# Query and key tiles of the next batch normalised and split on GpSimd, transposed in fp16, and lookup picks placed elsewhere

### What is the reference?

```python
def attn(x, w_qkv, b_qkv, q_ln_w, k_ln_w, w_out, b_out):
    q, k, v = split(x @ w_qkv + b_qkv, 3)
    q = q * rsqrt(mean(q*q) + 1e-6) * q_ln_w
    k = k * rsqrt(mean(k*k) + 1e-6) * k_ln_w
    probs = softmax(where(causal, q @ k.T / 4, min))     # per head
    return (probs @ v) @ w_out + b_out
def ffn(x, lut, gate_idx, up_idx, down_idx):
    h = silu(x @ lut[gate_idx].T) * (x @ lut[up_idx].T)
    return h @ lut[down_idx].T
x = x + attn(layernorm(x), ...)
x = x + ffn(layernorm(x), ...)
```

### What was edited?

Four things are done. In the bodies, GpSimd normalises q and k of a tile and splits the result into two fp16 parts in `qkh`; in the prologue VectorE does so. TensorE transposes the two parts with eight fp16 transposes, and ScalarE copies the bank of 128x1024 fp16 out in one instruction, where VectorE's subtraction `parts` fell. The 48 picks of a body are moved: none in most of periods 4 to 19, two in each period from 20 on. In the prologue x is asked for in four pieces, the index loads wait until x and the weights have landed, and the memset of `ks` is written as fp32 pairs and placed before the roots of the rows.

```diff
@@ -18,6 +19,7 @@
 LEAST = -3.0e38
 LIFT = 256.0
 STEP = 4096.0
+STEP_PAIR = struct.unpack("<f", struct.pack("<ee", STEP, STEP))[0]
 
 
 class Tally:
@@ -151,7 +153,9 @@
 
     def lut_steps(p):
 
-        return 2 if p % NPER in (3, NPER - 2) else 1
+        if p >= FIRST_X + 2 * RT:
+            return 2
+        return {0: 2, 1: 1, 2: 1, 3: 2, FIRST_X: 1, FIRST_X + 2 * RT - 1: 1}.get(p, 0)
 
     assert sum(lut_steps(p) for p in range(NP)) == NLUT * LUTB
 
@@ -403,7 +410,8 @@
         @block.sync
         def _(sp):
             n = Tally(sp)
-            sp.dma_start(xin[:, :, :], x_rows[0]).then_inc(x_in, 16)
+            for i in range(RT // 2):
+                sp.dma_start(xin[:, 2 * i:2 * i + 2, :], x_rows[0][:, 2 * i:2 * i + 2, :]).then_inc(x_first[i], 16)
             sp.dma_start(bias_row[:, 0:3 * D], b_qkv.partition_broadcast(3)).then_inc(bias_in, 16)
             sp.dma_start(bias_row[:, 3 * D:], b_out.partition_broadcast(3)).then_inc(bias_in, 16)
             sp.dma_start(w_stage, w_qkv.rearrange("(k p) n -> p k n", p=P)).then_inc(weights_in, 16)
@@ -553,17 +561,34 @@
             def roots_of_qk(t):
 
                 pool.wait_ge(ss_ready, n(ss_ready))
-                nc.gpsimd.tensor_scalar(sse[:, t % 2, :], ss[:, t % 2, :], D * 1e-6, None, ALU.add).then_inc(pool_self, 1)
+                nc.gpsimd.tensor_scalar(sse[:, t % 2, :], ss[:, t % 2, :], D * 1e-6, 1.0 / (D * LIFT * LIFT), ALU.add,
+                                        ALU.mult).then_inc(pool_self, 1)
                 pool.wait_ge(pool_self, n(pool_self))
                 nc.gpsimd.tensor_tensor(rs[:, t % 2, :], sse[:, t % 2, :], minus_half[:, 0:2],
                                         ALU.pow).then_inc(rs_ready, 1)
+
+            def qk_norm(t):
+
+                pool.drain()
+                pool.wait_ge(rs_ready, n(rs_ready))
+                for i in range(2):
+                    last = nc.gpsimd.tensor_scalar(qkn[:, i * D:(i + 1) * D], qkraw[:, t % 2, i * D:(i + 1) * D],
+                                                   rs[:, t % 2, i:i + 1], None, ALU.mult)
+                last.then_inc(pool_self, 1)
+                pool.wait_ge(pool_self, n(pool_self))
+                nc.gpsimd.tensor_tensor(qkn[:, D:], qkn[:, D:], lnw[:, 0:D], ALU.mult).then_inc(pool_self, 1)
+                pool.wait_ge(pool_self, n(pool_self))
+                nc.gpsimd.tensor_copy(qkh[:, t % 2, 0, :], qkn[:, :]).then_inc(pool_self, 1)
+                pool.wait_ge(pool_self, n(pool_self))
+                nc.gpsimd.tensor_tensor(qkh[:, t % 2, 1, :], qkn[:, :], qkh[:, t % 2, 0, :],
+                                        ALU.subtract).then_inc(qkn_ready, 1)
 
             pool.sem_inc(pool_self, -3)
             nc.gpsimd.memset(vaug[:, :, :, :].rearrange("p t h c -> p (t h c)"), 0.0).then_inc(pool_self, 1)
             pool.wait_ge(pool_self, n(pool_self))
             nc.gpsimd.memset(vaug[:, :, :, HD:HD + 1], 1.0).then_inc(vaug_made, 1)
+            nc.gpsimd.memset(ks_all[:, :, :, :].rearrange("p g h s -> p (g h s)").bitcast(F32), STEP_PAIR).then_inc(steps_made, 1)
             roots_of_rows(RT)
-            nc.gpsimd.memset(ks_all[:, :, :, :].rearrange("p g h s -> p (g h s)"), STEP).then_inc(steps_made, 1)
             for kind, t in STEPS:
                 if kind == "QK":
                     roots_of_qk(t)
@@ -578,6 +603,8 @@
                     for job in jobs[p]:
                         if job[0] == "QK":
                             roots_of_qk(job[1])
+                        elif job[0] == "R":
+                            qk_norm(job[1])
                         elif job[0] == "S":
                             roots_of_rows(TC)
                     if nxt and p == max(STATS_AT_PERIOD):
@@ -631,13 +658,17 @@
             def t_part(t):
                 act.wait_ge(misc_act, n(misc_act))
                 k, m = banks.of("T", t)
-                nc.scalar.copy(parts[:, 0, :, t * P:(t + 1) * P],
-                               m.rearrange("p (a r) -> p a r", a=4)).then_inc(p1_ready, 1)
+                nc.scalar.copy(parts[:, :, :, t * P:(t + 1) * P],
+                               m.bitcast(F16).rearrange("p (i a r) -> p i a r", i=2, a=4)).then_inc(bank_free[k], 1)
+                if t % 2 == 1:
+                    act.drain().then_inc(parts_ready, 1)
 
             banks = Banks()
 
 
             full = (OC - 1) * P
+            act.wait_ge(x_first[RT // 2 - 1], 16)
+            act.wait_ge(weights_in, 16)
             for i, src in enumerate((gate_idx, up_idx)):
                 act.dma_start(idx_gu[:, i, 0:OC - 1, :], src[0:full, :].rearrange("(c p) d -> p c d", p=P)).then_inc(idx_in, 16)
                 act.dma_start(idx_gu[0:LAST, i, OC - 1, :], src[full:, :]).then_inc(idx_in, 16)
@@ -654,6 +685,7 @@
                     qk_part(t)
                 elif kind == "T":
                     t_part(t)
+                    act.drain().then_inc(qkh_read, 1)
             act.wait_ge(wout_in, 16)
             nc.scalar.copy(woh[:, :, :], wout_stage).then_inc(w_hi, 1)
 
@@ -809,9 +841,11 @@
 
                 return nc.vector.tensor_scalar(to, row, mv[:, t, 0:1], rstd[:, t:t + 1], ALU.subtract, ALU.mult)
 
-            def batch_stats(i):
-
-                if i == 0:
+            def batch_stats(i, first=False):
+
+                if first:
+                    dve.wait_ge(x_first[i], 16)
+                elif i == 0:
                     dve.wait_ge(x_in, n(x_in, 16))
                 for t in (2 * i, 2 * i + 1):
                     nc.vector.bn_stats(stats[:, t, :], xin[:, t, :])
@@ -828,12 +862,17 @@
 
             def qk_norm(t):
 
+                own()
                 dve.wait_ge(rs_ready, n(rs_ready))
-                nc.vector.tensor_scalar(qkn[:, 0:D], qkraw[:, t % 2, 0:D], rs[:, t % 2, 0:1], float(D ** 0.5) * LIFT,
-                                        ALU.mult, ALU.mult)
+                nc.vector.tensor_scalar(qkn[:, 0:D], qkraw[:, t % 2, 0:D], rs[:, t % 2, 0:1], None, ALU.mult)
                 nc.vector.scalar_tensor_tensor(
                     out=qkn[:, D:], in0=qkraw[:, t % 2, D:], scalar=rs[:, t % 2, 1:2], in1=lnw[:, 0:D],
-                    op0=ALU.mult, op1=ALU.mult).then_inc(qkn_ready, 1)
+                    op0=ALU.mult, op1=ALU.mult)
+                own()
+                nc.vector.tensor_copy(qkh[:, t % 2, 0, :], qkn[:, :])
+                own()
+                nc.vector.tensor_tensor(qkh[:, t % 2, 1, :], qkn[:, :], qkh[:, t % 2, 0, :],
+                                        ALU.subtract).then_inc(qkn_ready, 1)
 
             def x_part(t):
                 dve.wait_ge(high_ready, n(high_ready))
@@ -841,15 +880,6 @@
                 cols = slice(t % TC * P, (t % TC + 1) * P)
                 nc.vector.tensor_tensor(xTl[:, t // TC, :, cols], m[:, 0:D].rearrange("p (k r) -> p k r", k=KD),
                                         xTh[:, t // TC, :, cols].bitcast(F32), ALU.subtract).then_inc(bank_free[k], 1)
-
-            def t_part(t):
-                dve.wait_ge(p1_ready, n(p1_ready))
-                k, m = banks.of("T", t)
-                cols = slice(t * P, (t + 1) * P)
-                nc.vector.tensor_tensor(parts[:, 1, :, cols], m.rearrange("p (a r) -> p a r", a=4),
-                                        parts[:, 0, :, cols], ALU.subtract).then_inc(bank_free[k], 1)
-                if t % 2 == 1:
-                    signal(parts_ready)
 
             def fill_part(group, f, par):
 
@@ -887,7 +917,7 @@
 
             dve.sem_inc(xn_free, 2)
             for i in range(RT // 2):
-                batch_stats(i)
+                batch_stats(i, True)
             dve.wait_ge(bias_in, 16 * 2)
             nc.vector.tensor_copy(bias_cut[:, 0, :], bias_row[:, :])
             own()
@@ -912,7 +942,7 @@
             nc.vector.tensor_scalar(escale[:, :], wpow[:, :], 1.0 / (LIFT * LIFT * float(HD ** 0.5)), None,
                                     ALU.mult).then_inc(scale_ready, 1)
             own()
-            nc.vector.tensor_scalar(lnw[:, 0:D], lnw[:, 0:D], winv[:, 0:1], float(D ** 0.5) * LIFT, ALU.mult, ALU.mult)
+            nc.vector.tensor_scalar(lnw[:, 0:D], lnw[:, 0:D], winv[:, 0:1], None, ALU.mult)
             own()
             dve.wait_ge(w_hi, n(w_hi))
             nc.vector.tensor_tensor(wql[:, :, :], w_stage, wqh[:, :, :].bitcast(F32), ALU.subtract).then_inc(w_cut, 1)
@@ -1031,9 +1061,6 @@
                     for job in jobs[p]:
                         job_part(job)
                     fill_parts(2 * p + 1)
-                    for job in jobs[p]:
-                        if job[0] == "R":
-                            qk_norm(job[1])
                     if nxt:
                         for i in STATS_AT_PERIOD.get(p, ()):
                             batch_stats(i)
@@ -1147,10 +1174,11 @@
                 project("QK", t)
 
             def transpose_qk(t):
-                m = take("T", t)
+                m = take("T", t).bitcast(F16).rearrange("p (i a r) -> p i a r", i=2, a=4)
```

(17 more changed lines are left out.)

### What did one profiled run look like?

How to read it: one execution, slowest core, us unless ns; L and a number is a source line. 1 busy time by engine, 2 the same in 40 slices (tenths; PEclk the granted TensorE clock), 3 DMA queues, 4 the chain that set the end, 5 groups by cost and what they waited for, 6 DMA issues and landing times.

```text
span 979.2 us, 20068 instructions
## 1 busy us (share of the span) xinstructions
PE 775.6 (79%) x7366; PEld 484.8 (50%) x7366; DVE 740.4 (76%) x2227; ACT 485.7 (50%) x750; POOL 242.3 (25%) x237
## 2 busy tenths in 40 slices
PE   0734678787887878785888877798779899999998
PEld 0520444343454434343444434454335687888887
DVE  8528787889978788994888799768883466667675
ACT  1450366666655666663575666467788112121111
POOL 6220043435424433542343434300000000000000
PEclk9965599999999999998898999989999799999999
DMA  5032200002230000324001012230001011111100
GB/s 184 22 102 60 77 2 24 22 23 89 75 110 12 23 23 29 90 69 111 12 2 44 24 55 82 70 79 2 2 14 46 31 45 43 43 43 43 42 25 21
DMA packets 52999, 46.89 MB, mean 48 GB/s; under 512 B 7494, under 2 KB 46249, under 8 KB 52908
## 3 DMA queue, kind: packets, MB, share of 16 engines
q1 hardware_dynamic: 51196, 43.57, 14.8%
q10 hardware_dynamic: 1712, 2.11, 0.6%
HBM read 28.61 MB, written 16.78 MB: 46 GB/s over the span
## 4 chain that ended last, share of the span: by engine, by line
DVE 43%; PE 41%; ACT 7%; issue 5%; PEld 1%; POOL 0%; ACTq 0%; DVEq 0%; DMA 0%; PEldq 0%; SPq 0%; POOLq 0%
DVE maxj L864 14%; PE sc L1375 10%; DVE mfull L868 10%; PE ov L1327 6%; PE mx L1164 4%; DVE picked L1046 4%; PE sc L1191 3%; PE mx L1393 3%; ACT probs L725 3%; PE ms L1139 2%; DVE parts L849 2%; PE mx L1139 2%; PE ms L1164 2%; DVE xnT L1079 1%; PE sc L1186 1%
## 5 line engine op out<-in xcount | busy, mean ns | idle before, releaser
L725 ACT ACTIVATE probs<-sc,escale 128x1024 f32<-128x1024 f32 x320 | 321.9, 1032 | 122.7 <-PE sc L1191 113.0
L589 POOL TENSOR_TENSOR wlook<-wlook,picked 128x484 f32 (+1 forms) x144 | 177.3, 1237 | 296.9 <-DVE picked L1046 296.5
L864 DVE CUSTOM_DVE_ANT_0 maxj<-mx,causal 128x128 bf16<-128x128 f32 (+3 forms) x344 | 152.7, 484 | 18.1 <-PE mx L1164 9.9
L1327 PE MATMUL ov<-probs,vaug 128*32 128x256 f32 (+1 forms) x2560 | 165.7, 378 | 0.0
L1164 PE MATMUL mx<-ks,qs 48*128 48x512 f16 (+3 forms) x518 | 120.1, 351 | 49.9 <-DVE mdiag L864 23.6
L868 DVE TENSOR_REDUCE mfull<-mx 128x1 f32<-128x512 f32 x174 | 115.2, 684 | 32.6 <-PE mx L1164 20.4
L1191 PE MATMUL sc<-qs,ks 50*128 50x256 f16 (+1 forms) x1280 | 121.9, 269 | 18.5 <-issue 9.9
L1327 PEld LDWEIGHTS ov<-probs,vaug 128*32 128x32 f32 x2560 | 68.7, 112 | 69.9 <-issue 40.6
L1164 PE MATMUL ms<-ks,qs 48*128 48x512 f16 (+3 forms) x250 | 78.3, 355 | 25.8 <-DVE mdiag L864 10.3
L864 DVE CUSTOM_DVE_ANT_0 maxj<-ms,causal 128x384 bf16<-128x384 f32 (+3 forms) x168 | 77.5, 489 | 25.2 <-PE mx L1164 20.8
L551 POOL TENSOR_TENSOR rstd<-var,minus_half 128x4 f32<-128x4 f32 (+1 forms) x12 | 16.4, 1370 | 319.0 <-DVE var L806 319.0
(11 more groups left out here) (208 smaller groups left out, 1440.6 us busy)
## 6 DMA issues: line engine op xcount, KB each, us to landing
parts_scratch<-parts SPq DMA_DIRECT2D x16, 512.0 KB, 3.2
qs<-parts_scratch SPq DMA_DIRECT2D x96, 64.0 KB, 2.3
ks<-parts_scratch SPq DMA_DIRECT2D x96, 64.0 KB, 2.3
xin<-in_L_attn_x_dram SPq DMA_DIRECT2D x4, 1024.0 KB, 7.2
xres<-in_L_attn_x_dram SPq DMA_DIRECT2D x32, 128.0 KB, 2.2
x_scratch<-x2t SPq DMA_DIRECT2D x32, 128.0 KB, 1.7
xin<-x_scratch SPq DMA_DIRECT2D x8, 512.0 KB, 3.9
out_dram<-x2t SPq DMA_DIRECT2D x32, 128.0 KB, 1.7
```

Source lines behind the costliest of these rows:

```text
L589: nc.gpsimd.tensor_tensor(w, w, picked[:, step % 2, 0:LW], ALU.add).then_inc(picked_free, 1)
L725: nc.scalar.activation(probs[:, u % NPROBS, :, 0:w], sc[:, u % 2, :, 0:w], ACT.Exp, scale=escale[:, 0:1]).then_inc(exp_done, 1)
L864: last = nc.vector.tensor_tensor_reduce(out=maxj[:, k, col:col + w], in0=src, in1=causal[:, BANK - w:], scale=1.0, scalar=LEAST, op0=ALU.a ...
L1327: last = nc.tensor.matmul(ov[32 * h:32 * (h + 1), QC - w:QC], vaug[:, kt, g * GH + h, :], probs[:, u % NPROBS, h % 2 * HP + h // 2, 0:w], ...
```

### What were the times without the change?

| what | value |
|---|---|
| time, median of 3 (lowest to highest) | 978.82 us (975.13 to 981.93) |
| profiled execution: own time, span | 981.04 us, 979.2 us |
| TensorE matmul (PE) busy | 775.6 us (79%) |
| VectorE (DVE) busy | 740.4 us (76%) |
| ScalarE (ACT) busy | 485.7 us (50%) |
| GpSimd (POOL) busy | 242.3 us (25%) |
| chain that ended last | DVE 43%, PE 41%, ACT 7%, issue 5% |
| GpSimd `wlook` add, 128x484 f32 | 144 of 1,237 ns |
| ScalarE `probs` exponential, 128x1024 | 320 of 1,032 ns |
| mean granted TensorE clock | 0.933 |

### Faster or slower?

The kernel now needs 1.8% more time.

| | before | after |
|---|---|---|
| median | 978.23 us | 995.59 us |
| ratio to before, 95% interval | 1 | 1.0179 (1.0142 to 1.0217) |
| span of the profiled execution | 979.2 us | 993.6 us |
| mean granted TensorE clock | 0.933 | 0.914 |

A forecast was written before the change was run, and what follows sets the result against it. VectorE was taken as the limit in the bodies, with TensorE close behind. 4.5 us off per body, 13 us for three, plus 4 us in the prologue gave 17 us off: 962 us, range 943 to 982.

The forecast's parts named there:

- the price of the picks in the second half of a body: Second half of each body: gains 7.4 us of picks (16 x 465 ns), of which 5.5 us counted as showing.
- The estimate for GpSimd: Bodies: GpSimd's new work takes 4 to 5 us a tile; T comes two periods after R, so nothing should wait.
- The first half: First half of each body: loses 19.5 us of VectorE work, about half counted, 10 us off.
- The prologue: Prologue: smaller, earlier memset lets row norms end some 5 us sooner; longer norm and split return about 1; 4 us off.
- The slower side: First half TensorE-bound, giving only 3 us; second pays 7.4 in full, GpSimd's split delays VectorE: about 990 us; slower chance 0.10.

### Why was the prediction wrong?

The prediction was 962 us, 17 us off; measured were 17 us on, 995.59 against 978.23 us. The main cause is the moving of the lookup picks: the changed kernel with its picks spread as before took 961.8 us, 33.8 us less, and the kernel before with the picks moved alone took 1003.7 us, 2.4% more than before. That 961.8 us is also the time forecast is chance, as the forecast had the moved picks in it. Below, a body's first half is its periods 0 to 19 and its second half its periods 20 to 39, which got the moved picks; only the three bodies that prepare a next batch are meant. Against the forecast the profiled executions lost some 23 us in the three second halves, 8.5 us in the first halves and 2 us in the prologue.

**The step that failed** is the price of the picks in the second half of a body. The prediction counted 16 picks of 465 ns as at most 7.4 us, of which 5.5 us would show. The second halves grew by 12.5, 13.8 and 13.0 us. VectorE bounds this stretch, as the prediction said: before, it was busy for 70.7 of 76 us. But TensorE, which was busy for 61 of those 76 us, was taken as an engine with slack, and its clock as fixed; the adds that GpSimd makes of the picks were given no price. With two picks in every period the reductions come later, TensorE waits for them, and its clock falls to half: 66 us in the three second halves together, against 3 us before. In a stretch at half clock TensorE was busy for all of 3.40 us and VectorE for 2.12, so VectorE waits in turn; its idle time in a second half went from between 5 and 8 us to between 12 and 15 us. Two spare matmuls ahead of each unit's scores in the second halves show the price: they cost 13.5 us in the changed kernel with its picks spread as before, whose second halves had 9 us at half clock, and made the changed kernel itself 5.1 us faster while its half-clock time fell from 66 to 23 us. If the matmuls themselves cost alike in both, the half-clock time they removed had cost 18.6 us by the medians and 14.8 us by the second halves of the profiled executions. The Trainium skill, "TensorE: Matmul & The Clock Gate", section "HAM oscillation — how this bites in real kernels", tells of a kernel that is throttled again at each of its waits for DMA. The trace agrees for a wait on VectorE: TensorE had work for 0.92 of 3.40 us at full clock, and the next 10.2 us were at half.

**The estimate for GpSimd** was right in size and wrong in its conclusion. A tile's normalising and splitting takes 2 x 926 + 750 + 617 + 1,158 ns = 4.4 us there, within the 4 to 5 us given, and no transpose in a body of the changed kernel waited for it. But the prediction looked only at who waits for the split tile. The adds stand behind it in the same queue, and the doubled picks begin in the very period in which the last tile is split. VectorE idled 1.08 us for them and one pick took 1.40 us. With all the adds cut to 8 of 484 columns the changed kernel took 975.3 us, 20.3 us less, and two of its three second halves had only 7 and 3 us at half clock. So GpSimd's adds belong to the cause, partly through the clock; how much the same cut saves with the picks spread as before is open. GpSimd's new work also slows VectorE where the two meet: with the picks spread as before, a pick in the first half of body 1 took 576 ns instead of 466. The Trainium skill, "SBUF — State Buffer", section "SBUF: two separate sides", says that VectorE and GpSimd share a port pair, and that the instruction that starts first holds it to its end while the other is fully blocked, if VectorE's works in a two-port mode or reads two inputs from SBUF. The trace agrees: the pick began at 386.22 us under an add that ended at 387.34 us, and ended at 387.62 us. Which of the two kinds a pick is, no run here shows.

**The first half** was expected to give 10 us of the 19.5 us of VectorE work taken out, and gave 5.8, 6.5 and 9.2 us: the right direction, with 10 us against a measured mean of 7.2. The work taken out was not of equal worth. Moving the 16 picks alone in the kernel before changed the first halves by +0.1, -1.4 and -3.1 us, so little of their 7.4 us shortened the stretch. With the normalising and splitting moved and the picks kept in place, the first halves gained 3.2, 4.3 and 7.4 us. That this work stands in the chain that TensorE waits for, and picks do not, is likely but not shown, because the clock changed as well: it was 0.93, 0.98 and 0.93 there, against 0.90, 0.95 and 0.87 before, and TensorE's busy time fell by 2.2, 3.1 and 7.0 us, nearly as much as the stretches. With the picks moved alone it was 0.86, 0.91 and 0.87. A first half also varies by itself: the one of body 2 took 97.4 us in one kernel, at 0.93, and 101.4 us in another with the same instructions there, at 0.88. What holds is that both kinds of VectorE time were priced alike: picks were filling pauses in one half and were moved to where there are few.

**The prologue** was to give 4 us and gave 2.0 (2.0 to 3.2 in the traces of the other kernels with this prologue). The two row norms ended at 20.9 instead of 23.0 us, not 5 us sooner, because GpSimd's earlier memset, 3.56 us from 7.64 us on, met other VectorE work. A copy that otherwise takes 0.39 us took 3.81 us:

```profile
7.47 3.81 DVE L823 COPY later_b<-later 64x256 bf16<-64x256 bf16 x1
...
12.88 1.41 DVE L851 BATCH_NORM_STATS2 stats<-xin 128x6 f32<-128x256 f32 x4
```

The first of these lines is the copy, the second the row statistics, which began at 9.45 us before, with x asked for in one piece. The cutting of the biases came 3.4 us later in turn, the loads queued behind it too, and VectorE stood idle for 4.67 us ahead of the constants' product at 25.61 us. The projections began at 30.1 instead of 27.3 us; the later steps of the prologue more than made it up.

**The slower side** was given as 990 us at 0.10: 3 us off in a first half, 7.4 us on in a second half, and GpSimd holding up VectorE. The last part was seen; the size of the second half was missed there as well.

### What carries over to other kernels?

Work that sits in an engine's pauses is nearly free, and moving it may free little (16 picks of 465 ns gave 0 to 3 us a body here): before moving filler work, look in both stretches at what the engine's idle time is, not only at the sum. In a stretch bound by another engine, look also at how busy TensorE is left: when more work on the bounding engine starves it, the half clock can add nearly as much again as the work itself (5 to 6 us beside 7.4 us here). And when work moves to an idle engine, check what already stands in that engine's queue at the same place, above all where a double buffer ties it back to the engine that was to be relieved.

### What did the runs show of the hardware?

Two spare matmuls of 256 columns per unit in the second halves made a kernel 5.1 us faster, with 43 us less at half clock, and cost 13.5 us in a kernel that had only 9 us at half clock to win. In one execution, the same stretch of three bodies took 81.3, 82.6 and 87.8 us, with the granted clock at 0.96, 0.98 and 0.86.

GpSimd's costs are not in order of their arithmetic; the groups of the kernel after, with busy us and mean ns:

```profile
L575 POOL TENSOR_SCALAR qkn<-qkraw,rs 128x256 f32<-128x256 f32 x48 | 44.0, 926 | 4.5 <-POOL rs L567 3.9 <-issue 0.6
L583 POOL TENSOR_TENSOR qkh<-qkn,qkh 128x512 f16<-128x512 f32 x24 | 27.8, 1158 | 1.9
...
L579 POOL TENSOR_TENSOR qkn<-qkn,lnw 128x256 f32<-128x256 f32 x24 | 18.0, 750 | 2.0
L581 POOL CAST qkh<-qkn 128x512 f16<-128x512 f32 x24 | 14.8, 617 | 1.6
```

A multiply by one scalar per partition over 256 columns (926 ns) is dearer than a multiply of two tensors of that size (750 ns), and a cast of 512 columns (617 ns) is the cheapest of the four. A memset of GpSimd, which reads nothing, lay from 7.64 to 11.20 us over a small VectorE copy, which took 3.81 instead of 0.39 us; the copy before it took 3.62 us, in both kernels, while another memset of 3.51 us ran.
